# Projection stages, PSUM banks and the static timetable of a fused attention and expert-layer kernel

## The edit

- Query/key chunks no longer go with the values of the same sequence. Those of rounds 1, 2 and 3 are spread over units 3 to 63, those of rounds 4 to 7 over units 64 to 223; before, rounds 1 and 2 went there and rounds 3 to 7 followed. Values stay a round ahead of their use. Each sequence's input is now loaded once for its query/key chunks and once for its values, after the first four.
- Two PSUM banks had been kept for score pieces and two for rows and side stages. All four are now one pool: up to three pieces in flight, and at most two side stages with a bank.
- `pv` is placed for two blocks at once, with eight matmul instructions back to back.
- `g_keep` waits for the logits two rounds earlier, and many durations in the tables are others. `OVERDUE` goes from 8 to 12.

```diff
+    AHEAD = 3
+    BEHIND = 3
+    def qk_turn_of(m):
+        k = m - SLOTS
+        if k < AHEAD * SLOTS:
+            return BEHIND + k * (2 * SPAN - BEHIND) // (AHEAD * SLOTS)
+        k -= AHEAD * SLOTS
+        return 2 * SPAN + k * (ROUNDS - 3) * SPAN // ((ROUNDS - 1 - AHEAD) * SLOTS)
+    def value_turn(n):
+        m, c = divmod(n, 2)
+        r, slot = divmod(m, SLOTS)
+        return (r - 1) * SPAN + (BEHIND if r == 1 else 0) + 7 * slot + 4 + c
+    LOADS = [(m % 2, m, "both", 0) for m in range(SLOTS)]
+    LOADS += sorted([(0, m, "qk", qk_turn_of(m)) for m in range(SLOTS, ROUNDS * SLOTS)] +
+                    [(1 if has_room(m) else 0, m, "v", value_turn(2 * m)) for m in range(SLOTS, ROUNDS * SLOTS)],
+                    key=lambda load: (load[3], load[2], load[1]))
...
-    OVERDUE = 8.0
+    OVERDUE = 12.0
+    POOL_BANKS = 4
+    PIECE_BANKS = 3
+    SIDE_BANKS = 2
...
             if kind == "fill_a":
-                busy = cols_piece(key[1]) * 0.42e-3 + 0.01
+                busy = cols_piece(key[1]) * 0.42e-3 + 0.055
...
             if kind == "fill_b":
-                busy = cols_b(key[1]) * 0.42e-3 + 0.07
+                busy = cols_b(key[1]) * 0.42e-3 + 0.11
...
             if kind == "pv":
-                busy = cols_b(key[1]) * 0.42e-3 + 0.2
+                busy = (cols_b(key[1] - 1) + cols_b(key[1])) * 0.42e-3 + 0.165
...
             if kind == "take":
-                busy = cols_piece(key[1]) * 1.0417e-3 + 0.078
+                busy = cols_piece(key[1]) * 1.0417e-3 + 0.11
...
-            "PE": [[("fill_a", k) for k in pieces], [("fill_b", k) for k in blocks], [("pv", k) for k in blocks],
+            "PE": [[("fill_a", k) for k in pieces], [("fill_b", k) for k in blocks],
+                   [("pv", (u, p)) for u, p in blocks if p % 2],
...
             if kind == "fill_a":
                 x_, c = key
-                if x_ * NP + c >= 2:
-                    yield "take", divmod(x_ * NP + c - 2, NP)
+                if x_ * NP + c >= PIECE_BANKS:
+                    yield "take", divmod(x_ * NP + c - PIECE_BANKS, NP)
...
                 if block(*key) >= NET:
-                    yield "pv", of_block(block(*key) - NET)
+                    yield "pv", pair_of(block(*key) - NET)
...
-            t = max(t, bank_until[b])
-            k = at["PE", 3]
-            if k < UNITS and len(bank_until) == 2:
-                wanted = ready("rows", k + 1)
-                others = [bank_end.get(c, 0.0) if bank_until[c] == float("inf") else 0.0 for c in bank_until if c != b]
-                if t + s.hold + MARGIN > wanted and others[0] + MARGIN > wanted:
-                    return None, t
-            return b, t
+            if not over[0] and len(side_held) >= SIDE_BANKS + (1 if of_first(s) else 0):
+                return None, t
+            return b, max(t, bank_until[b])
...
-        def piece_room(c):
-
-            width = PIECES[c][2] - PIECES[c][1]
-            return scores[:, c % 2 * WB:c % 2 * WB + width]
+        def piece_room(bank, c):
+
+            return bank_ap(bank)[:, 0:PIECES[c][2] - PIECES[c][1]]
...
-                pe.wait_ge(s_max, pieces_done(u, c - 2))
-                engine.matmul(piece_room(c), qs[0:ROWS_A, i * P:(i + 1) * P], ks[0:ROWS_A, low:high],
+                wait_bank(pe, stage.before)
+                engine.matmul(piece_room(stage.bank, c), qs[0:ROWS_A, i * P:(i + 1) * P], ks[0:ROWS_A, low:high],
                               start=True, stop=True).then_inc(s_a_filled, 1)
...
                     elif kind == "pv":
-                        att_v(*n)
+                        u, p = n
+                        att_v(u, p - 1)
+                        att_v(u, p)
```

More of the change, by code:

```diff
@@ L142, in block_kernel, with chunk_turn, has_room, x_room @@
     RUN = {g: 4 if g < GROUPS - 1 else 8 for g in range(GROUPS)}
[L144 to L150, removed]
     FIRST = 4 * SLOTS
+    AHEAD = 3
[6 more added lines that the diff above has]
+        return 2 * SPAN + k * (ROUNDS - 3) * SPAN // ((ROUNDS - 1 - AHEAD) * SLOTS)
+    def chunk_turn(n):
+        m, c = divmod(n, 4)
+        return qk_turn_of(m) + (c if m < (AHEAD + 1) * SLOTS else (0, 1, 3, 4)[c])
+    def value_turn(n):
+        m, c = divmod(n, 2)
+        r, slot = divmod(m, SLOTS)
+        return (r - 1) * SPAN + (BEHIND if r == 1 else 0) + 7 * slot + 4 + c
+    def has_room(m):
+        return m < 3 * SLOTS
+    LOADS = [(m % 2, m, "both", 0) for m in range(SLOTS)]
+    LOADS += sorted([(0, m, "qk", qk_turn_of(m)) for m in range(SLOTS, ROUNDS * SLOTS)] +
+                    [(1 if has_room(m) else 0, m, "v", value_turn(2 * m)) for m in range(SLOTS, ROUNDS * SLOTS)],
+                    key=lambda load: (load[3], load[2], load[1]))
+    LOAD_OF = {(what, m): i for i, (_, m, whats, _) in enumerate(LOADS)
+               for what in (("qk", "v") if whats == "both" else (whats,))}
+    def x_room(i):
+        return LOADS[i][0], len([k for k in range(i + 1) if LOADS[k][0] == LOADS[i][0]])
+    def x_before(i):
+        was = [k for k in range(i) if LOADS[k][0] == LOADS[i][0]]
+        return was[-1] if was else None
     def first_chunk_job(n):
-        return [Stage("qk_a", n, hold=3.3, after=(("x_load", n // 4), ("qk_b", n - 1))),
+        return [Stage("qk_a", n, hold=3.3, after=(("x_load", LOAD_OF["qk", n // 4]), ("qk_b", n - 1))),
                 Stage("qk_b", n),
@@ L176, in value_job @@
         room = (("pv", ((r - 1) * SPAN - SLOTS + slot, TB - 1)),) if r >= 2 else ()
-        return [Stage("v_a", n, hold=3 if r == 0 else 2.6, after=(("x_load", m), ("v_b", n - 1))), Stage("v_b", n),
+        return [Stage("v_a", n, hold=3 if r == 0 else 2.6, after=(("x_load", LOAD_OF["v", m]), ("v_b", n - 1))), Stage("v_b", n),
                 Stage("v_move", n, frees=True, after=room + (("v_move", n - 1),))]
     def gate_job(m):
-        return [Stage("g_x", m, hold=1.5, after=(("x_load", m), ("w_center", 0))), Stage("g_turn", m, frees=True), Stage("g_keep", m)]
+        return [Stage("g_x", m, hold=1.5, after=(("x_load", LOAD_OF["qk", m]), ("w_center", 0))), Stage("g_turn", m, frees=True),
+                Stage("g_keep", m, after=tuple(("f_logit", (m // SLOTS // KT - 2) * QUADS + q) for q in range(QUADS)))]
     def with_gate(m):
@@ L327, in put, with x_stage @@
             placed[s.kind, s.key] = True
[L329 to L332, removed]
+        def x_stage(i):
+            was = x_before(i)
+            if was is None:
+                return Stage("x_load", i)
+            _, m, whats, _ = LOADS[was]
+            free = (("v_b", 2 * m + 1),) if whats != "qk" else ()
+            if whats != "v":
+                free += (("qk_b", 4 * m + 3),) + ((("g_x", m),) if with_gate(m) else ())
+            return Stage("x_load", i, after=free)
         def cols_a(p):
@@ L499, in timetable @@
         done = {}
-        bank_until = {b: 0.0 for b in range(2)}
+        bank_until = {b: 0.0 for b in range(POOL_BANKS)}
+        bank_of, side_held = {}, set()
         over = [False]
@@ L557, in due @@
                     t = min(t, due("take", (x_, c + 1)) - work("take", (x_, c + 1))[0])
-                if c + 2 < NP:
-                    t = min(t, due("fill_a", (x_, c + 2)) - work("fill_a", (x_, c + 2))[1] - HANDOVER)
+                if c + PIECE_BANKS < NP:
+                    ahead = (x_, c + PIECE_BANKS)
+                    t = min(t, due("fill_a", ahead) - work("fill_a", ahead)[1] - HANDOVER)
             elif kind == "fill_a":
@@ L562, in due @@
             elif kind == "pv":
-                k = block(*key) + NET
+                k = block(*key) - 1 + NET
                 t = start_of(("exp_b", of_block(k))) - HANDOVER if k < BLOCKS else start_of(main[-1]) + 10
             elif kind == "o_move":
-                t = due("pv", (key + 1, 0)) - 0.7 if key + 1 < UNITS else start_of(main[-1]) + 10
+                t = due("pv", (key + 1, 1)) - 0.9 if key + 1 < UNITS else start_of(main[-1]) + 10
             elif kind == "rows_out":
@@ L690, in choose @@
                     continue
-                if o[0] == "rows":
+                if o[0] in ("rows", "fill_a"):
                     b = min(bank_until.values())
@@ L741, in commit_main @@
             s = Stage(kind, key)
-            if kind == "rows":
+            if kind in ("rows", "fill_a"):
                 s.bank = min(bank_until, key=lambda k: (bank_until[k], -k))
                 s.before = used_by.get(s.bank)
-                rows_bank[key] = s.bank
+                bank_of[o] = s.bank
                 bank_until[s.bank] = float("inf")
-                bank_end[s.bank] = t + 0.7
             if kind == "rows_copy":
-                s.bank = rows_bank[key]
+                s.bank = bank_of["rows", key]
                 used_by[s.bank] = ("rows", key)
+            if kind == "take":
+                s.bank = bank_of["fill_a", key]
+                used_by[s.bank] = ("take", key)
             put(engine, s, 1)
@@ L787, in commit_side @@
             if s.frees:
```

(46 more changed lines are left out.)

59 lines of the change are left out of this document (26 added, 33 removed).

## The computation

```python
qkv = x @ Wqkv                                   # x: (16, 1024, 256)
for i in range(16):                              # heads, one after the other
    q_rot, k_rot = rotate(q[:, i]), rotate(k[:, i])
    att = q_rot @ k_rot.T * scale
    if cascade_bias is not None:
        att = att + cascade_w[i - 1] * cascade_bias
    att = softmax(where(causal, -inf, att))
    head_outputs.append(att @ v[:, i])
    cascade_bias = mean(att, axis=1, keepdims=True)
x = layernorm(x + concatenate(head_outputs) @ Wproj)
sel, rw = argmax(x @ gate_w.T), sigmoid(max(x @ gate_w.T))
x = layernorm(x + expert[sel](rw * x))           # silu(g) * u, then w_down
```

## Where the time went without the edit

| | before |
|---|---|
| median time | 3427.57 us (3421.42 to 3430.92) |
| profiled execution: time, span | 3421.42 us, 3421.5 us |
| TensorE matmul busy | 3079.1 us, 90% |
| ScalarE busy | 3055.5 us, 89% |
| VectorE busy | 2747.6 us, 80% |
| GpSimd busy | 2127.2 us, 62% |
| moved by DMA | 371.12 MB, mean 108 GB/s |
| chain of work that ended last | TensorE 36%, VectorE 8%, issue 7%, ScalarE 5% |

### Profiler output for the unedited kernel

The page is one execution under the profiler, slowest core; times in us unless marked ns, Lnnn a source line. Parts: engine busy times, 40 slices in busy tenths (PEclk is TensorE's granted clock), DMA queues, the critical chain, the costliest instruction groups (busy, mean ns, idle before and its releaser), DMA issues.

```text
span 3421.5 us, 95130 instructions
## 1 busy us (share of the span) xinstructions
PE 3079.1 (90%) x29668; PEld 1592.4 (47%) x29668; DVE 2747.6 (80%) x9925; ACT 3055.5 (89%) x8882; POOL 2127.2 (62%) x6194
## 2 busy tenths in 40 slices
PE   7898888888999899999999989999999988989855
PEld 3444444443544445554554434555455544544544
DVE  7777777777888788888988897888888987888754
ACT  4999999999989989999999998999999999989634
POOL 6556566564655467876666666777766645666245
PEclk8999999999999999999999999999999999999976
DMA  5322223223334324444433423444334433444354
GB/s 164 94 79 87 85 59 87 76 73 90 93 101 111 104 84 120 120 123 131 128 111 112 123 64 110 116 120 145 104 111 117 125 83 100 130 118 136 97 185 126
DMA packets 270810, 371.12 MB, mean 108 GB/s; under 512 B 61669, under 2 KB 177389, under 8 KB 270304
## 3 DMA queue, kind: packets, MB, share of 16 engines
q1 hardware_dynamic: 255056, 326.65, 33.2%
q0 software_dynamic: 14976, 37.34, 3.8%
q10 hardware_dynamic: 272, 1.05, 0.1%
HBM read 260.02 MB, written 104.40 MB: 107 GB/s over the span
## 4 chain that ended last, share of the span: by engine, by line
PE 36%; DVE 8%; issue 7%; ACT 5%; POOL 4%; SPq 2%; DMA 1%; another core or an unknown queue 1%; POOLq 0%; DVEq 0%; ACTq 0%
PE pv L1240 8%; PE scores L1209 7%; PE scores L1222 6%; DVE att_a L1527 4%; PE side L1369 3%; PE side L1269 2%; ACT att_t L1406 2%; ACT att_a L1396 2%; PE side L1295 2%; PE side L1376 1%; PE scores L1224 1%; PE side L1283 1%; PE scores L1369 1%; SPq L2028 1%
## 5 line engine op out<-in xcount | busy, mean ns | idle before, releaser
L1396 ACT ACTIVATE att_a<-att_a,neg_max 128x128 f32<-128x128 f32 (+7 forms) x2048 | 1609.8, 786 | 52.5 <-DVE neg_max L1527 48.7
L1406 ACT ACTIVATE att_t<-scores 128x1024 f32<-128x1024 f32 (+7 forms) x2048 | 1343.0, 656 | 68.7 <-PE scores L1224 53.7
L1527 DVE CUSTOM_DVE_ANT_0 att_a<-scores,window 128x512 f32<-128x512 f32 (+3 forms) x2048 | 1146.8, 585 | 240.2 <-PE scores L1209 133.7
L1209 PE MATMUL scores<-k_stack,q_stack 99*128 99x512 bf16 (+3 forms) x3072 | 919.0, 335 | 132.6 <-DVE neg_max L1527 112.1
L1240 PE MATMUL pv<-att_t,v_sb 128*32 128x256 f32 (+7 forms) x16384 | 898.8, 299 | 1.9 <-ACT att_t L1406 1.7
L1222 PE MATMUL scores<-q_stack,k_stack 104*128 104x512 bf16 (+3 forms) x3072 | 842.7, 332 | 62.8 <-ACT att_t L1406 50.2
L1527 DVE CUSTOM_DVE_ANT_0 att_a<-scores,window,neg_max 128x512 f32<-128x512 f32 (+3 forms) x1024 | 557.8, 545 | 110.4 <-PE scores L1209 92.9
L1209 PEld LDWEIGHTS scores<-k_stack,q_stack 99*128 99x128 bf16 x3072 | 280.1, 98 | 572.8 <-DVE neg_max L1527 345.6
L1240 PEld LDWEIGHTS pv<-att_t,v_sb 128*32 128x32 f32 x16384 | 340.0, 108 | 413.0 <-issue 334.1
L1222 PEld LDWEIGHTS scores<-q_stack,k_stack 104*128 104x128 bf16 x3072 | 275.3, 98 | 402.4 <-issue 197.9
L1224 PE MATMUL scores<-identb,mask 128*128 128x128 bf16 x2048 | 451.9, 222 | 0.0
(11 more groups left out here) (307 smaller groups left out, 4367.5 us busy)
## 6 DMA issues: line engine op xcount, KB each, us to landing
runner_r<-in_experts SPq DMA_DIRECT2D x137, 384.0 KB
qk_parts<-of_proj SPq DMA_DIRECT2D x128, 384.0 KB
of_proj<-in_xt SPq DMA_DIRECT2D x29, 1024.0 KB
q_stack<-qk_parts SPq DMA_DIRECT2D x256, 96.0 KB
k_stack<-qk_parts SPq DMA_DIRECT2D x256, 96.0 KB
q_stack<-qk_parts SPq DMA_DIRECT2D x256, 64.0 KB
k_stack<-qk_parts SPq DMA_DIRECT2D x256, 64.0 KB
head_out<-o_sb SPq DMA_DIRECT2D x252, 64.0 KB
```

Of the source, the lines that this page charges most:

```text
L1209: engine.matmul(piece_room(c), qs[0:ROWS_A, i * P:(i + 1) * P], ks[0:ROWS_A, low:high], start=True, stop=True).then_inc(s_a_filled, 1)
L1396: engine.activation(taken, taken, EXP, scale=-1.0, bias=neg_max[:, n, i:i + 1], accum_out=row_sum[:, n, i:i + 1]).then_inc(s_exp_a, 1)
L1406: engine.activation(att_t[:, ring:ring + end - base], scores[:, base:end], EXP, accum_out=col_sum[:, n, j:j + 1]).then_inc(s_exp_b, 1)
L1527: engine.tensor_tensor_reduce(out=att_a[:, ring + low:ring + high], in0=piece_room(c), in1=window[:, T - A_LONG[p] + low:T - A_LONG[p] + h ...
```

## Forecast, written ahead of the run

ScalarE was taken to bound the kernel from 300 to 700 us, with ScalarE and TensorE both nearly full from 700 to 3100 us. The sum was 3427.6 - 60 = 3368 us, range 3305 to 3440.

## Measured

The kernel now needs 1.7% less time.

The kernel after takes 3370.82 us (median of four, 3361.70 to 3378.79), against 3428.49 us before: a ratio of 0.9834, 95% interval 0.9813 to 0.9855, a gain of 57.7 us. The profiled execution went from a span of 3421.5 to 3366.5 us.

What follows compares the result with a forecast made beforehand.

Steps and rivals of the forecast that it cites:

- ScalarE bounds, and that only its idle time can go: ScalarE's own work stays unchanged; from 700 to 3100 us only some of its 156.5 us idle can be gained.
- 60 was the term: Expected gain from ScalarE's idle time, 700 to 3100 us: about half of 111 us, put at 60 us.
- its waits for expert products would stay: From 700 to 3100 us, ScalarE's 26.4 us of waits for expert products were expected to remain.
- a pair saves 0.05 to 0.1 us of TensorE: Paired value products save a start and a drain: 50 to 100 us of TensorE in 1024 pairs, not all on the path.
- a third piece lets TensorE run ahead: A third piece in flight lets TensorE run further ahead of VectorE; its piece weight loads waited 253.2 us.
- moving 16 query/key chunks ahead: 16 chunks leave the crowded stretch for where TensorE has 42 us to spare in 400: about 18 to 29 us.
- the end after attention stays as it is: The stretch behind attention, like the start, was expected to stay about as long as before.
- The way to the other side: Side stages keep piece banks and final exponentials wait for later products: about 40 us lost, about 3465 us; slower 0.17.

## Looking back

### Why the prediction was right, and what it did not see

The forecast was 3368 us; 3370.8 us were measured (3428.5 before), inside the range of 3305 to 3440. That the two lie 3 us apart is partly luck: several terms of the sum were off, and their errors cancelled.

**The main cause.** The gain of 58 us has two parts. The first needs neither pairs nor new durations. With single products and the old durations in the timetable, and with the rest of the change (four PSUM banks in one pool, so that a third score piece can be in flight, and the new pace of the query/key chunks), the kernel took 3403.14 us: 25 us less than before (27 by the ratio). Most of it is the banks, as far as one can tell from the other side: with their old split alone put back into the kernel after, it took 3395.95 us, 25 us more. The second part, 32 us, is pairs of value products with the new durations, in a timetable that goes on planning about 2.2 us of fixed cost a unit for TensorE (what its stages cost besides their columns). With the products put back one by one and the plan kept at 2.20 us, the kernel took 3402.95 us. Neither half of this second part works alone: new durations without pairs are worth nothing (3402.95 against 3403.14 us; by the ratios 0.9945 against 0.9920, with intervals that overlap), and pairs without new durations took 3441.40 us, 38 us more than without pairs. The query/key chunks at their old pace gave 3380.58 us: about 10 us, at the edge of what these runs resolve.

**That ScalarE bounds, and that only its idle time can go.** Right. Span minus busy went from 366.0 to 324.0 us, and from 700 to 3100 us from 156.5 to 111.0 us: 45.5 us less, where 60 was the term. Its waits for scores and for row maxima there fell from 83.3 to 51.3 us. That its waits for expert products would stay was wrong for that stretch: 26.4 us became 7.3 + 7.3 us.

**That a pair saves 0.05 to 0.1 us of TensorE, 50 to 100 us, not all on the path.** The mechanism was right, the size a little low: 0.11 us by the busy time, 0.14 us in the timeline. The cost removed is the change of tile shape: a short product took 0.20 us when a full-array matmul followed and 0.09 us when another 128*32 one did, and the piece of 512 columns ahead of a product took 0.31 us where it took 0.22 us ahead of a full-array matmul. The Trainium skill, TensorEngine Tiling (Array Packing), section Key Properties, states that such a change drains TensorE. About 32 of the 110 us reached the end.

**That a third piece lets TensorE run ahead.** Right: its weight loads for pieces waited 88.8 us for VectorE from 700 to 3100 us, where they had waited 253.2, and 185.8 us with the old banks put back.

**That moving 16 query/key chunks ahead takes 18 to 29 us of TensorE out of the crowded stretch.** The figure held by luck. It was worked out from 33 chunks in 36.3 us, but a chunk is two matmul instructions with two records each, so the 66 records are 16.5 chunks, and 16 chunks are about 35 us. Not all of the 16 left the stretch: from 700 to 3100 us the time of these matmuls fell from 182.1 to 156.3 us, 26 us, and their records from 330 to 282, which is 12 chunks. The gain was also put in the wrong place. With the old pace attention itself was 14.6 us shorter; it was the stretch behind attention that grew by 19.5 us, because 55 instead of 45 tiles of expert work were left for it.

**That the end after attention stays as it is.** Wrong by 13 us: 213.4 us became 226.5, since 45 tiles and not 39 came behind attention. Attention gained 68.1 us, more than the total.

**The step that was missing: the durations in the timetable.** The prediction gave them no term. They cost no instruction, and they were the most sensitive part: with all of them back at their old values the kernel took 3441.40 us, 70 us more, and slower than before the change. What matters among them is the sum of TensorE's planned fixed costs. The old plan had 2.28 us a unit; a pair planned at 0.165 us, where two single products had 0.4, cut it to 1.34 us. Pairs put into the kernel before with this plan took 3487.53 us, 57 us slower, and 3424.59 us with nothing but a pair's planned time raised by 0.235 us. In the kernel after, the new durations of the two fills restore the plan to 2.20 us, and alone they bring the kernel with the old durations from 3441.40 to 3391.07 us. A fuller plan is as bad: single products planned at 0.15 us, 2.74 us a unit, ended attention 41 us earlier than in the kernel after and the program 80 us later, at 3450.87 us, with 78 tiles left behind attention.

The better plans were not the truer ones. From the timelines I estimate TensorE's real fixed costs as about 1.5 us a unit with pairs and 2.4 with single products: 0.01 us for each of 12 pieces, 0.06 (the mask's own matmul) for each of 8 fills of transposed scores, 0.63 - 0.48 = 0.15 us for a pair or 0.57 - 0.43 = 0.14 for a single product (1152 and 1024 columns at the plan's 0.42 ns), and 0.08 for the way in to either. Both plans tried in the kernel before were near that, 2.28 with singles and 1.34 with pairs, and the second lost 57 us. The best kernel plans 2.20 us where the estimate has 1.5. What these runs show is that the sum steers how many side stages go in among attention's, and that 2.20 to 2.28 us did well where 1.34 and 2.74 did not.

**The way to the other side.** It was to be side stages holding banks that pieces need, and exponentials that wait for a later product. Neither was seen: ScalarE's waits for scores fell, and pairs in the kernel before, with its plan kept at 2.28 us, gave a ratio of 0.9996. The slow side existed all the same, through the plan.

Left open: how the further 20 us of the other durations (side stages, VectorE, GpSimd, `OVERDUE`) divide; what the split loads and the earlier `g_keep` are worth; whether single products planned between 0.0825 and 0.15 us would narrow the 32 us; and whether pairs pay with two piece banks.

### What to carry to other kernels

Where a model of the chip fixes the order of the work, changing the price of one entry shifts everything that is fitted in around it: pairs entered near their own price cost 57 us here, though the hardware did less. After a faster instruction sequence, try the plan's total at its old value too. Judge such a plan in two places, the main stretch and the one behind it: too light a plan delays the main work (attention's end at 3274.8 and 3230.2 us with 1.34 us a unit), too full a plan pushes the side work behind it (78 tiles and 350.2 us with 2.74). Small matmuls that use column tiles are best issued together, since each change of tile shape cost TensorE about 0.1 us here.

### What the runs showed of the hardware that was not expected

- The change from 128*32 weights to 128*128 costs about 0.11 us of TensorE even between matmuls of the same type (0.09 against 0.20 us for the same 32-column product), and the change to 128*32 costs 0.08 us before it (a 512-column piece took 309 ns against 225 in the median).
- Loading the input twice for most sequences (400.48 MB moved instead of 371.12, a DMA share of 0.40 instead of 0.39 from 700 to 3100 us) cost nothing that shows: from 700 to 3100 us neither TensorE nor ScalarE waited for such a load in either kernel.
- ScalarE's two exponentials have longer records in the kernel after, 802 and 672 ns in the mean against 786 and 656, and yet they cost no more: the next record starts as late as before (903 ns after a final exponential of 1024 columns in both kernels). The records overlap more with the next ones, so their length alone says nothing of the cost.
